# Expert part in units of two pairs, with the last lower halves of tokens and two casts on VectorE

### What does this kernel compute?

```python
t = t + _L0_ffn_ref(_ln_t(t), ...)          # t: (32 images, 256 tokens, 64 channels)

def _L0_ffn_ref(x, Wr, br, W1, b1, W2, b2, gamma, beta):
    logits = jnp.mean(x, axis=1) @ Wr + br  # one routing per image
    routing_weights = jax.nn.softmax(logits, axis=-1)
    ...
    top_w, top_i = jax.lax.top_k(rw_tok, K) # K = 2 of 8 experts
    top_w = jax.nn.softmax(top_w, axis=-1)
    xf = x.reshape(N, D)
    h = jax.nn.gelu(jnp.einsum('nd,edf->enf', xf, W1) + b1[:, None, :], approximate=False)
    y = jnp.einsum('enf,efd->end', h, W2) + b2[:, None, :]
    ...
    out = _layer_norm(out + x, gamma, beta) # over the 64 channels
    return out
```

### What does the change do?

The expert part goes in nine units: seven of two pairs and two of one pair (pairs 14 and 15). The turns to tokens and back, the square, variance, inverse root, normalisation, finish and store are made once a unit. Hidden products, gelus, mixes and residual adds stay one a pair. h and W2 have four buffers (SLOTS), z four; the y of two pairs share a bank, and the last two pairs have banks of their own. Both residual adds of a unit wait for its second mix. The hardware loops of ScalarE and VectorE are gone; all turns are written out. The lower halves of units 3 to 7 (LATE = 5), and the casts of units 6 and 7, which were ScalarE's, are made on VectorE between its copy of b2_mix and the first residual add. The diff is cut to its core.

```diff
-LATE = 2
+LATE = 5
 WARM_TURNS = 6
 W1_TOP, TINY = 512.0, 2.0 ** -100
 CAPACITY = float(-(-BATCH * TOK * 5 // (4 * E)))
 LOAD_CAP = CAPACITY / TOK
-DEPTH = 4
+SLOTS = 4
+TWOS = (PAIRS - 2) // 2
...
-        w2_s = sb("w2_s", [128, 2, 2, TOPK, C])
-        h_s = sb("h_s", [128, 2, 2, TOPK, TOK])
-        z_s = sb("z_s", [128, 2, TOK])
-        zq_s = sb("zq_s", [128, 2, 4, C + 1])
-        zv_s = sb("zv_s", [128, 2, 4])
-        zr_s = sb("zr_s", [128, 2, 4])
-        zn_s = sb("zn_s", [128, 2, 2, 128])
+        w2_s = sb("w2_s", [128, SLOTS, 2, TOPK, C])
+        h_s = sb("h_s", [128, SLOTS, 2, TOPK, TOK])
+        z_s = sb("z_s", [128, 2, 2, TOK])
+        zq_s = sb("zq_s", [128, 2, 2, 4, C + 1])
+        zv_s = sb("zv_s", [128, 2, 2, 4])
+        zr_s = sb("zr_s", [128, 2, 2, 4])
+        zn_s = sb("zn_s", [128, 2, 2, 2, 128])
...
-        ps_y = bank(4)[:, 0:TOK]
-        ps_zc = bank(5)[:, 0:TOK]
-        ps_zt = [bank(6 + r)[:, 0:TOK] for r in range(2)]
+
+        last = range(PAIRS - 2, PAIRS)
+        y_bank, zt_bank, zc_bank = dict(zip(last, (0, 2))), dict(zip(last, (1, 3))), dict(zip(last, (4, 7)))
...
+        def ps_y(i):
+            return of_bank(y_bank, 4, i)
+
+        def ps_zt(i):
+            return of_bank(zt_bank, 6 + (i // 2) % 2, i)
+
+        def ps_zc(i):
+            return of_bank(zc_bank, 5, i)
+
+        def unit_pairs(u):
+
+
+            return range(2 * u, 2 * u + 2) if u < TWOS else range(u + TWOS, u + TWOS + 1)
...
-            for i in range(PAIRS):
-                sp.wait_ge(s_o, i + 1)
-                sp.dma_start(out_cm[:, i, :], xs[:, i, :]).then_inc(s_out, 16)
-            sp.wait_ge(s_out, 16 * PAIRS)
+            for u in range(TWOS + 2):
+                i = unit_pairs(u)
+                pairs = slice(i[0], i[-1] + 1)
+                sp.wait_ge(s_o, u + 1)
+                sp.dma_start(out_cm[:, pairs, :], xs[:, pairs, :]).then_inc(s_out, 16)
+            sp.wait_ge(s_out, 16 * (TWOS + 2))
...
+            def mix(i):
 
                 pe.wait_ge(s_gelu, i + 1)
                 pe.wait_ge(s_w2s, i + 1)
-                if follows(i, 1):
-                    pe.wait_ge(s_z, i)
+                if i >= 2 and i not in y_bank:
+                    pe.wait_ge(s_z, 2 * (i // 2))
...
+            def turn_z(u):
+
+                if 2 <= u < TWOS:
+                    pe.wait_ge(s_zn, u - 1)
+                for i in unit_pairs(u):
+                    pe.wait_ge(s_z, i + 1)
+                    for h in range(2):
+                        at = slice(h * HALF, (h + 1) * HALF)
+                        mm = nc.tensor.transpose(ps_zt(i)[:, at], z_s[:, (i // 2) % 2, i % 2, at], const("ident"))
                 mm.then_inc(s_zt, 1)
 
-            def turn_out(i, r):
-
-                pe.wait_ge(s_zn, i + 1)
-                if follows(i, 1):
-                    pe.wait_ge(s_o, i)
-                for h in range(2):
-                    mm = nc.tensor.transpose(ps_zc[:, h * HALF:(h + 1) * HALF], zn_s[:, r, h, :], const("ident"))
+            def turn_out(u):
+
+                pe.wait_ge(s_zn, u + 1)
+                if 1 <= u < TWOS:
+                    pe.wait_ge(s_o, u)
+                for i in unit_pairs(u):
+                    for h in range(2):
+                        mm = nc.tensor.transpose(ps_zc(i)[:, h * HALF:(h + 1) * HALF], zn_s[:, (i // 2) % 2, i % 2, h, :],
+                                                 const("ident"))
                 mm.then_inc(s_zc, 1)
...
+            numbers = expert_numbers(ON_PE, 1)
             pe.wait_ge(s_rv, routed("b2_mix"))
-
-            for i in range(1, PAIRS + DEPTH):
-                r = i % 2
-                if 2 <= i < PAIRS:
-                    hidden(i, numbers)
-                run(mix, i - 1, 1 - r)
-                if i % 2 and i + 1 < PAIRS:
-                    numbers = expert_numbers(ON_PE, (i + 1) // 2)
-                run(turn_out, i - 4, r)
-                run(turn_z, i - 2, r)
+            mix(0)
+            hidden(2, numbers)
+            mix(1)
+            hidden(3, numbers)
+            numbers = expert_numbers(ON_PE, 2)
+            for u in range(1, TWOS):
+                hidden(2 * u + 2, numbers)
+                turn_z(u - 1)
+                hidden(2 * u + 3, numbers)
+                if u >= 2:
+                    turn_out(u - 2)
+                mix(2 * u)
+                mix(2 * u + 1)
+                if u + 1 < TWOS:
+                    numbers = expert_numbers(ON_PE, u + 2)
+            mix(PAIRS - 2)
+            turn_z(TWOS - 1)
+            mix(PAIRS - 1)
+            turn_z(TWOS)
+            turn_out(TWOS - 2)
+            turn_z(TWOS + 1)
+            for u in range(TWOS - 1, TWOS + 2):
+                turn_out(u)
...
+            def gelu(i, images=range(2)):
+
+                if i >= SLOTS and 0 in images:
+                    act.wait_ge(s_y, i + 1 - SLOTS)
...
+            gelu(0)
+            gelu(1)
+            gelu(2)
+            gelu(3)
+            for u in range(1, TWOS):
+                gelu(2 * u + 2, [0])
+                square_z(u - 1)
+                gelu(2 * u + 2, [1])
+                gelu(2 * u + 3)
+            for u in range(TWOS - 1, TWOS + 2):
+                square_z(u)
...
+            for u in range(2):
+                for i in range(2 * u, 2 * u + 2):
+                    scale_w2(i, numbers)
+                numbers = expert_numbers(ON_POOL, u + 1)
+            for u in range(1, TWOS):
+                for i in range(2 * u + 2, 2 * u + 4):
+                    scale_w2(i, numbers)
+                if u + 1 < TWOS:
+                    numbers = expert_numbers(ON_POOL, u + 2)
+                inverse_root_z(u - 1)
+            for u in range(TWOS - 1, TWOS + 2):
+                inverse_root_z(u)
...
-                    (split_low, 1), (normalise, 1, 6), (split_low, 2), (split_low, 3), (normalise, 1, 7),
-                    (split_low, 4), (split_low, 5),
+                    (split_low, 1), (normalise, 1, 6), (split_low, 2), (normalise, 1, 7),
...
+            def add_residual(i):
+
+                dve.wait_ge(s_y, i + 1 if i in y_bank else 2 * (i // 2) + 2)
+                if i >= 4:
+                    dve.wait_ge(s_zt, i // 2 - 1)
...
-                last = isinstance(i, int) and i - 3 == PAIRS - 1
-                if last:
-                    run(variance_z, i - 3, 1 - r)
-                run(normalise_z, i - 4, r)
-                if not last:
-                    run(variance_z, i - 3, 1 - r)
-                run(add_residual, i - 1, 1 - r)
-                run(finish, i - 4, r)
-                if isinstance(i, int) and 1 <= i <= LATE:
-                    split_low(2 * GROUPS - LATE + i - 1)
-                if isinstance(i, int) and 2 <= i <= 3:
-                    add_beta(2 * GROUPS - 4 + i)
-                if isinstance(i, int) and i == DEPTH - 1:
+            dve.wait_ge(s_x1b, GROUPS - 1)
+            for j in range(2 * GROUPS - 2, 2 * GROUPS):
+                dve.wait_ge(s_high, j)
+                nc.vector.tensor_copy(tl_half[:, 0, hsl(j), :], tl_cm[:, hsl(j), :]).then_inc(s_high, 1)
+            for j in range(2 * GROUPS - LATE, 2 * GROUPS):
+                split_low(j)
+            for u in range(1, TWOS):
+                add_residual(2 * u - 2)
+                add_residual(2 * u - 1)
+                if u >= 2:
+                    normalise_z(u - 2)
+                variance_z(u - 1)
+                if u >= 2:
+                    finish(u - 2)
+                if u <= 2:
+                    add_beta(2 * GROUPS - 3 + u)
+                if u == 3:
                     dve.wait_ge(s_x1c, 2)
-
-            dve.wait_ge(s_x1b, GROUPS - 1)
-            over_pairs(dve, turn)
+            add_residual(PAIRS - 4)
+            add_residual(PAIRS - 3)
+            normalise_z(TWOS - 2)
+            add_residual(PAIRS - 2)
+            variance_z(TWOS - 1)
+            add_residual(PAIRS - 1)
+            finish(TWOS - 2)
+            variance_z(TWOS)
+            variance_z(TWOS + 1)
+            normalise_z(TWOS - 1)
+            normalise_z(TWOS)
+            finish(TWOS - 1)
+            normalise_z(TWOS + 1)
+            finish(TWOS)
+            finish(TWOS + 1)
```

More of the change, by code:

```diff
@@ L190, in build, with of_bank, unit, unit_bank @@
         ps_h = [ps[:, r * 1024:(r + 1) * 1024] for r in range(2)]
-        ps_y = bank(4)[:, 0:TOK]
-        ps_zc = bank(5)[:, 0:TOK]
-        ps_zt = [bank(6 + r)[:, 0:TOK] for r in range(2)]
+        last = range(PAIRS - 2, PAIRS)
+        y_bank, zt_bank, zc_bank = dict(zip(last, (0, 2))), dict(zip(last, (1, 3))), dict(zip(last, (4, 7)))
+        def of_bank(single, shared, i):
+            return bank(single[i])[:, 0:TOK] if i in single else bank(shared)[:, (i % 2) * TOK:(i % 2 + 1) * TOK]
+        def ps_y(i):
[6 more added lines that the diff above has]
+            return range(2 * u, 2 * u + 2) if u < TWOS else range(u + TWOS, u + TWOS + 1)
+        def unit(a, u):
+            i = unit_pairs(u)
```

(123 more changed lines are left out.)

### What does the profiler show before the change?

How to read it: one execution, slowest core, us unless ns; L and a number is a source line. 1 busy time by engine, 2 the same in 40 slices (tenths; PEclk the granted TensorE clock), 3 DMA queues, 4 the chain that set the end, 5 groups by cost and what they waited for, 6 DMA issues and landing times.

```text
span 121.6 us, 3891 instructions
## 1 busy us (share of the span) xinstructions
PE 111.0 (91%) x1389; PEld 88.4 (73%) x1389; DVE 81.2 (67%) x212; ACT 82.8 (68%) x219; POOL 69.6 (57%) x111
## 2 busy tenths in 40 slices
PE   6999899999999999999988799999999999999621
PEld 6899687979898999888777677566766677666410
DVE  1048999995346566977999773365676566756961
ACT  4046515657864468268989478999989999999310
POOL 2049999703300079655589002669978879788360
PEclk9999999999999999999999999999999999999997
DMA  2999300000000000000031445434311211121122
GB/s 55 323 326 277 82 5 0 5 0 8 0 5 8 0 5 0 5 0 0 0 69 41 95 102 106 95 66 88 88 46 49 86 43 43 49 78 54 43 86 86
DMA packets 9841, 7.66 MB, mean 63 GB/s; under 512 B 992, under 2 KB 9568, under 8 KB 9824
## 3 DMA queue, kind: packets, MB, share of 16 engines
q1 hardware_dynamic: 9824, 7.43, 22.3%
HBM read 3.23 MB, written 2.10 MB: 44 GB/s over the span
## 4 chain that ended last, share of the span: by engine, by line
PE 66%; DVE 14%; ACT 7%; issue 4%; POOL 3%; DMA 2%; SPq 0%; DVEq 0%; POOLq 0%; ACTq 0%
PE ps L448 11%; PE ps L581 10%; PE ps L373 10%; PE ps L535 8%; PE ps L390 4%; PE ps L411 4%; PE ps L601 4%; PE ps L382 3%; ACT h_s L722 3%; DVE var L822 3%; PE ps L457 3%; DVE tm L827 2%; PE ps L591 2%; DMA xs<-in_x 2%; POOL zr_s L802 2%
## 5 line engine op out<-in xcount | busy, mean ns | idle before, releaser
L756 POOL TENSOR_TENSOR rstd<-var,minus_half 128x8 f32<-128x8 f32 x16 | 27.2, 1722 | 13.0 <-DVE var L822 13.0
L722 ACT ACTIVATE h_s<-ps,b_sel,back_sel 128x256 f32<-128x256 f32 x64 | 31.1, 580 | 1.8 <-PE ps L535 1.2
L793 POOL TENSOR_TENSOR w_s<-w_all,w_sel 128x64 f32<-128x64 f32 x64 | 17.8, 309 | 10.3 <-DVE onehot_w L1038 8.4
L802 POOL TENSOR_TENSOR zr_s<-zv_s,minus_half 128x4 f32<-128x4 f32 x16 | 16.4, 1025 | 7.2 <-DVE zv_s L1056 7.0
L373 PE MATMUL ps<-consts,xs 128*128 128x128 f32 x128 | 18.3, 298 | 0.7 <-DVE xs L928 0.5
L373 PEld LDWEIGHTS ps<-consts,xs 128*128 128x128 f32 x128 | 16.6, 207 | 2.1 <-issue 1.0
L581 PE MATMUL ps<-h_s,w_s 128*64 128x256 f32 x128 | 17.3, 392 | 0.5 <-DVE b_mix L1041 0.3
L448 PE MATMUL ps<-V,T 64*64 64x65 f32 (+1 forms) x448 | 17.1, 221 | 0.1
L535 PE MATMUL ps<-tl_split,w_split 128*128 128x256 f16 x128 | 16.8, 274 | 0.0
L625 ACT ACTIVATE sq<-ps 128x512 f32<-128x512 f32 x16 | 9.5, 597 | 10.4 <-PE ps L373 10.4
L1049 DVE SCALAR_TENSOR_TENSOR z_s<-ps,b_mix,tl_cm 128x256 f32<-128x256 f32 x16 | 7.7, 484 | 12.7 <-PE ps L581 12.7
(11 more groups left out here) (125 smaller groups left out, 181.0 us busy)
## 6 DMA issues: line engine op xcount, KB each, us to landing
xs<-in_x SPq DMA_DIRECT2D x8, 256.0 KB, 5.3
tl_split<-tl_half SPq DMA_DIRECT2D x32, 64.0 KB, 2.1
out_y<-xs SPq DMA_DIRECT2D x16, 128.0 KB, 1.7
w_all<-in_w SPq DMA_DIRECT2D x3, 256.0 KB, 6.3
smalls<-in_smalls SPq DMA_DIRECT2D x1, 178.0 KB, 5.6
consts<-in_consts SPq DMA_DIRECT2D x1, 97.5 KB, 4.7
consts<-in_consts SPq DMA_DIRECT2D x1, 64.0 KB, 1.9
```

Source lines behind the costliest of these rows:

```text
L722: a = nc.scalar.activation(h_s[:, r, b, k, :], ps_h[r][:, at:at + TOK], ACT.Gelu, scale=of_pair(back_sel, 2 * i + b)[:, k:k + 1], bias=of_ ...
L756: nc.gpsimd.tensor_tensor(rstd[:, n, j, :], var[:, n, j, :], minus_half[:, 0:4 * HP], ALU.pow)\
L793: a = nc.gpsimd.tensor_tensor(w2_s[:, r, b, k, :], w2_all[:, bass.ds(e, 1), :].rearrange("f e c -> f (e c)"), of_pair(w_sel, 2 * i + b)[:, ...
L802: nc.gpsimd.tensor_tensor(zr_s[:, r, :], zv_s[:, r, :], minus_half[:, 0:4], ALU.pow).then_inc(s_zr, 1)
```

### What were the times without the change?

| | us |
|---|---|
| median of three runs | 123.24 (123.1 to 124.45) |
| the profiled execution, its own time | 123.48 |
| its span | 121.6 |
| TensorE busy | 111.0 (91%) |
| ScalarE busy | 82.8 (68%) |
| VectorE busy | 81.2 (67%) |
| GpSimd busy | 69.6 (57%) |

### What did the forecast say?

The prediction took TensorE, almost never idle from first hidden product to last mix, as the bound. Terms of -0.55, -1.0, -0.4 and +0.1 us were summed to -1.9 us, giving 121.3 us, range 119.9 to 123.0.

### Faster or slower?

Change in run time: -1.6%.

The changed kernel takes 121.29 us (median of four runs, 120.78 to 121.63), the kernel before 123.23 us (median of four, 123.1 to 124.45). The ratio is 0.9841 with a 95% interval of 0.9807 to 0.9874: 1.6% faster. A ratio is the estimate that belongs to its interval and can differ a little from the quotient of the two medians. The profiled execution took 121.63 us with a span of 119.6 us, 2.0 us less than the span before.

A forecast was written before the change was run, and what follows sets the result against it.

The forecast's parts named there:

- What bounds the stretch: First hidden product to last mix: TensorE sets the pace, never idle, 2.47 us a pair, and no product is taken away.
- The lower half moved from ahead of the last normalisation to behind the routing: Before the expert part: one of two lower halves (1.20 us together) moves behind the routing, for -0.55 us.
- The two casts off ScalarE, with four buffers: Start of the stretch: gelus run back to back and TensorE fills idle time with hidden products 4 and 5, -1.0 us.
- Fewer changes between kinds of product: TensorE, units by twos: one change of about 0.15 us saved in each of six units, -0.9 us at best, counted -0.4.
- The cut for the turn that waits for two residual adds: Turn of z on TensorE: waiting for two residual adds was why the saving was counted as -0.4, not -0.9 us.
- The end: After the last mix: two pairs share a 1.72 us power, double normalisation and finish precede the last single ones, +0.1 us.
- VectorE's seven moved operations: On VectorE: the moved operations, some 4 us, end before the first residual add is urgent.
- The strongest way to the other side: Turn of z stalls TensorE 0.6 us in each of six units, about 124.9 us; slower by over 1% had chance 0.08.

### Why the prediction came out

The main cause of the gain: in units of two pairs the two mixes stand back to back on TensorE, which sets the pace of the expert part, so a unit pays once and not twice for going into and out of the mixes. With the turn back of a unit put between its two mixes, and everything else of the change kept, the kernel took 123.21 us against 121.29 us, and 123.28 us for the kernel before on the same chip: no gain was left that can be told from noise (ratio 0.9967, interval 0.9921 to 1.0013). In the traces the stretch from the first hidden product to the last mix is 38.60 us before, 36.30 us after, and 37.71 us with the mixes parted. So 1.4 of the 2.3 us gained there are the mixes' neighbours; the other 0.9 us are two casts taken off ScalarE, and the longer end takes 0.7 us back. A mix behind another mix takes 0.87 us and one behind any other product 1.01 us, and the turn behind a mix takes 0.37 instead of 0.22 us. The mixes alone use the array as 128*64; that a change of tiling mode drains TensorE is what the Trainium skill, TensorEngine Tiling (Array Packing), section Key Properties, states, and the 0.11 to 0.15 us on either side of the mixes agree with it. No run shows the draining itself, nor another product of that shape in its place, so why the neighbours cost is open.

The time came out as forecast, 121.29 us against 121.3, but not by the terms as they were set down, and the closeness is luck. Three of the four terms were off: the lower half by 0.35 us too much, the mixes by 1.0 us too little, the end by 0.6 us too little of a loss. These errors nearly cancel.

- What bounds the stretch: the prediction said TensorE, without idle, with no product taken away. Right: in the middle of it the chain of waits is TensorE alone, before and after. At its start, between 76 and 84 us, TensorE's weight loads waited 0.8 us for gelus before and 0.2 us after.
- The lower half moved from ahead of the last normalisation to behind the routing, counted as -0.55 us. The step that failed is that the next normalisation would move up by the whole 0.60 us of the operation taken away. It is worth 0.2 us. In the changed kernel the normalisation waits 0.33 us for GpSimd, whose two inverse roots (3.40 us from 63.17 us on) end only at 66.58 us. In the kernel before, the same two inverse roots, shown below the list, ended at 66.79 us and the normalisation began at 67.10 us, behind two lower halves that hid the wait; so no more than about 0.3 us was to be had. The first hidden product came 0.41 us earlier, but 0.22 us of that stood in the trace already ahead of all changed work.
- The two casts off ScalarE, with four buffers, counted as -1.0 us. Right in mechanism and nearly in size: with the casts and lower halves made as before and the units by twos kept, the kernel took 122.48 us, TensorE waited three times for gelus (0.23, 0.36 and 0.16 us), and the stretch grew by 0.9 us.
- Fewer changes between kinds of product, counted as -0.4 us, with -0.9 us named as the most. This step was mis-sized: it saves 1.4 us (37.71 less 36.30). The forecast counted one change of 0.15 us saved a unit. It is two, one into the mix and one out of it, 0.25 to 0.29 us together: 2.74 us for three mixes in a row, where 3 x 1.01 would be 3.03. The cut for the turn that waits for two residual adds was not needed: the hidden product ahead of the turn (0.98 us) covers the two adds (0.88 us), and the four turns take 0.44 to 0.49 us (0.62 in the first unit).
- The end, counted as +0.1 us. Also mis-sized: from the start of the last mix to the end it is 9.5 us instead of 8.8, +0.7. About 0.3 us is the row of inverse roots on GpSimd (1.65, 1.02, 1.01 us), whose last one ends 5.44 us behind the start of the last mix, against 5.12 before. With the wide one cut to four of its columns this went to 5.09 us, while the time (121.16 us) didn't move measurably. About 0.25 us is TensorE's granted clock, 0.50 in the last turns back, 0.70 us for two where 0.45 us were taken at the full clock. The rest is under 0.2 us.
- VectorE's seven moved operations, some 4 us, were to end before the first residual add is urgent. Right for the changed kernel: they take 4.5 us and no gap of TensorE stands behind them. It holds only because of the units by twos. With the move made alone in the kernel of one pair a turn, the second mix waited 2.73 us for the first residual add, and the kernel took 125.3 us against 123.28.
- The strongest way to the other side was that the turn of z would stall TensorE 0.6 us a unit. It didn't happen; TensorE has no such wait.

GpSimd's two inverse roots in the kernel before:

```profile
63.40 3.39 POOL L756 TENSOR_TENSOR rstd<-var,minus_half 128x8 f32<-128x8 f32 x2 [0.34 <-DVE var L822]
```

The forecast missed one thing: what the four buffers carry. With two buffers of h and W2 the changed order gives a gap of 1.75 us in every unit and 137.21 us. Four don't shorten a unit by themselves (with four of them and the mixes parted it took 5.00 us); they keep the order with both mixes at the end free of gaps.

The ledger, from spans: -0.2 us (lower half), -0.2 us (there before the changed work), -0.9 us (casts), -1.4 us (mixes together), +0.7 us (end) give -2.0 us, the difference of the spans 121.6 and 119.6. Each term comes from one profiled execution a kernel and is good to about 0.2 us.

### What carries over to other kernels?

Where one engine has no gap left, look at what the same instruction costs behind different neighbours: here a mix costs 1.01 or 0.87 us, and grouping two of them paid more than taking waits away. Count such a change at both sides, into the odd kind of product and out of it. Work taken from in front of an instruction moves it up only as far as its next input allows, so read the second wait before counting the first; and a move that is free in one order (2.73 us of waiting in the other) belongs to the order that makes it so.

### What did the runs show of the hardware?

TensorE's granted clock can fall in the last microseconds of the kernel, and the last turns back then cost half as much again. It was so in four of the five profiled kernels with units of two pairs: the changed one, and those with the mixes parted, with the last wide inverse root on four columns, and with two buffers each had a granted clock of 0.50 at their last two turns. In the changed kernel TensorE had been idle for 2.01 us up to 114.41 us and then 0.96 us up to 116.24 us. Its stretches (length, busy us of PE, PEld, DVE, ACT and POOL with counts, granted clock, DMA share, GB/s):

```profile
114.00:115.00 1.00, 0.59 (x5) 0.60 (x6) 0.68 (x2) 0.00 (x0) 0.70 (x2) 1.00 0.45 157
115.00:116.00 1.00, 0.28 (x3) 0.04 (x1) 0.90 (x2) 0.00 (x0) 0.50 (x1) 0.88 0.00 0
116.00:117.00 1.00, 0.69 (x2) 0.29 (x2) 0.61 (x3) 0.00 (x0) 0.00 (x0) 0.50 0.19 70
```

A granted clock of 0.50 is the lower level, 1.2 of 2.4 GHz. The fifth, with casts and lower halves made as before, had the same idle time (2.01 and 0.96 us) ahead of the same turns, and yet the full clock:

```profile
116.00:117.00 1.00, 0.35 (x2) 0.20 (x2) 0.99 (x3) 0.00 (x0) 0.00 (x0) 1.00 0.00 0
```

Its last two turns took 0.45 us, against 0.70. So the same order of turns can meet either level, with a quarter of a microsecond between them. The two profiled kernels of one pair a turn, whose longest idle time there was 1.26 us, kept the full clock in all their turns back. Whether the longer idle time with units of two pairs brings the fall isn't shown.
